# Norm steps and output projection spread over an attention group, token scaling on ScalarE, value and output weights multiplied on the chip

**Profiler page.** How to read it: one execution, slowest core, us unless ns; L and a number is a source line. 1 busy time by engine, 2 the same in 40 slices (tenths; PEclk the granted TensorE clock), 3 DMA queues, 4 the chain that set the end, 5 groups by cost and what they waited for, 6 DMA issues and landing times.

```text
span 849.9 us, 10524 instructions
## 1 busy us (share of the span) xinstructions
PE 804.0 (95%) x3606; PEld 441.6 (52%) x3606; DVE 505.1 (59%) x753; ACT 386.7 (45%) x781; POOL 431.4 (51%) x226
## 2 busy tenths in 40 slices
PE   5999899999999999999999899999989999989996
PEld 3688444444445544444454344445434443767774
DVE  4247676766765686766747776675685743522223
ACT  2424244555553454555426355452444454334442
POOL 5100057657558463757557757645474778204341
PEclk9999899999999999999999999999998999999999
DMA  9520052020130202021500000000000004333315
GB/s 292 134 100 1 27 241 100 1 101 25 75 121 1 100 1 100 0 101 48 167 0 26 13 7 1 1 2 0 7 7 13 1 1 169 146 101 100 112 57 174
DMA packets 15301, 56.85 MB, mean 67 GB/s; under 512 B 2577, under 2 KB 8977, under 8 KB 14449
## 3 DMA queue, kind: packets, MB, share of 16 engines
q1 hardware_dynamic: 12992, 50.00, 17.4%
q0 software_dynamic: 2256, 6.18, 2.0%
HBM read 48.88 MB, written 26.12 MB: 88 GB/s over the span
## 4 chain that ended last, share of the span: by engine, by line
PE 86%; DVE 8%; ACT 3%; issue 1%; DMA 0%; POOL 0%; ACTq 0%
PE ps L488 22%; PE ps L473 14%; PE ps L476 10%; PE ps L518 9%; PE ps L883 4%; PE ps L670 3%; PE ps L504 3%; PE ps L906 3%; DVE mxp L1334 3%; PE ps L578 2%; ACT big L964 2%; PE ps L532 2%; PE ps L800 1%; DVE big L1452 1%; PE ps L645 1%
## 5 line engine op out<-in xcount | busy, mean ns | idle before, releaser
L964 ACT ACTIVATE big<-ps 128x512 f32<-128x512 f32 (+1 forms) x416 | 225.7, 593 | 256.9 <-PE ps L476 253.5
L1334 DVE TENSOR_REDUCE mxp<-ps 128x1 f32<-128x804 f32 x256 | 246.2, 991 | 110.4 <-PE ps L520 109.8
L1213 POOL TENSOR_TENSOR big<-big 128x1024 f32<-128x1024 f32 x96 | 246.6, 2568 | 92.2 <-ACT big L964 87.0
L488 PE MATMUL ps<-big,kvn 128*64 128x512 f32 (+1 forms) x832 | 208.0, 619 | 0.0
L473 PE MATMUL ps<-arr 128*128 128x512 f32 (+1 forms) x416 | 187.5, 451 | 8.3 <-ACT big L964 8.3
L476 PE MATMUL ps<-arr 128*128 128x512 f32 (+1 forms) x416 | 166.1, 399 | 0.2 <-DMA arr<-mrow 0.2
L1209 POOL TENSOR_TENSOR big<-big 128x1024 f32<-128x1024 f32 x16 | 38.1, 2384 | 210.4 <-ACT big L964 210.4
L473 PEld LDWEIGHTS ps<-arr 128*128 128x128 f32 (+1 forms) x416 | 77.1, 185 | 81.9 <-ACT big L964 41.8
L518 PE MATMUL ps<-arr 64*128 64x402 f32 x256 | 97.7, 425 | 15.5 <-DVE mxp L1334 13.5
L518 PEld LDWEIGHTS ps<-arr 64*128 64x128 f32 x256 | 42.7, 187 | 123.6 <-issue 84.8
L488 PEld LDWEIGHTS ps<-big,kvn 128*64 128x64 f32 (+1 forms) x832 | 50.8, 138 | 98.5 <-issue 78.7
(11 more groups left out here) (197 smaller groups left out, 846.4 us busy)
## 6 DMA issues: line engine op xcount, KB each, us to landing
sorted_x<-in_blank SPq DMA_DIRECT2D x16, 1032.0 KB, 6.8
wgu_sb<-in_wgu SPq DMA_DIRECT2D x1, 5632.0 KB, 18.3
big<-in_wdn SPq DMA_DIRECT2D x1, 4096.0 KB, 12.6
big<-sorted_x SPq DMA_DIRECT2D x31, 129.0 KB, 2.1
big<-in_wq SPq DMA_DIRECT2D x4, 512.0 KB, 19.0
big<-in_wo SPq DMA_DIRECT2D x4, 512.0 KB, 6.2
big<-placed_y SPq DMA_DIRECT2D x4, 512.0 KB, 5.4
sorted_x<-in_blank SPq DMA_DIRECT2D x1, 1935.0 KB, 14.4
```

The source lines that it names most:

```text
L488: last = mm(ps[64 * r:64 * r + 64, 2, :], kvn[0:m, (g // UNITS) % 2, kt, :], probs[0:m, n % 4, r * 512:r * 512 + 512], start=kt == 0, stop ...
L964: acts(probs[0:m, n % 4, half * 512:half * 512 + 512], ps[0:m, half, :], ACT.Exp).then_inc(s_exp, 1)
L1213: nc.gpsimd.tensor_tensor(accP, accP, probs[:, n % 4, :], ALU.add).then_inc(s_addP, 1)
L1334: V.reduce_max(mxp[:, t, half:half + 1], ps[:, 4 + 2 * half:6 + 2 * half, 0:CW], AX.XY).then_inc(s_mrd, 1)
```

**Old kernel.**

- median of 3 runs: 850.57 us (849.28 to 852.2)
- the profiled execution's own time: 851.67 us
- its span in the trace: 849.9 us
- mean granted clock of TensorE: 0.983
- TensorE busy: 804.0 us (95%)
- VectorE busy: 505.1 us (59%)
- ScalarE busy: 386.7 us (45%)
- GpSimd busy: 431.4 us (51%)

**Task.**

```python
x = x + attn(layernorm(x))     # x (4, 256, 256): 4 batches of 256 tokens, D = 256
x = x + xattn(layernorm(x), ctx)   # 16 heads, 1601 context rows of 64
x = x + ffn(layernorm(x))      # router: 2 of 16 experts, and a shared expert

def attn(h):                   # one head of 256
    q, k, v = split(h @ w_qkv.T + b_qkv)
    p = softmax(q @ k.T / 16)
    return (p @ v) @ w_out.T + b_out

def xattn(h, c):               # b 4, s 256, l 1601, heads 16
    q_big = einsum('bshk,hkq->bshq', (h @ Wq.T).reshape(b, s, 16, 128), w_kc_q)
    kv = rope(c)
    q_r = einsum('bshq,hqr->bhsr', q_big, W_qr)
    k_r = einsum('bld,hdr->bhlr', kv, W_kr)
    a = softmax(einsum('bhsr,bhlr->bhsl', q_r, k_r))
    ctx_lat = einsum('bhsd,hkd->bshk', einsum('bhsl,bld->bhsd', a, kv), w_kc_kv)
    return ctx_lat.reshape(b, s, 2048) @ Wo.T
```

**Patch.** The value projection `V` is gone: `VO` multiplies the value and output weights once, `C` applies the softmax to the normed tokens themselves, and `O` multiplies by the product; `BO` makes the bias row. The projection of a batch is split in two halves at `kt` 7 and 9 with the residual at 10; the norm runs in steps at `kt` 0, 2, 3 (ScalarE) and 8; the scaling of tokens is on ScalarE at `kt` 9 and 10 in the three norms inside the loop. One key copy of ScalarE and the difference of VectorE come one `kt` later. Routing steps are moved, the register loads of the first experts are put ahead of three shared-expert steps, and one last addition behind two others.

```diff
-        early = """LN1.0 LE1.0 F.0 F.1 LT1.0 LT1.1 LN1.1 F.2 LE1.1 F.3 QK.0 QK.1 QK.2 QK.3 LT1.2 V.0 LT1.3 S.0 V.1 S.1
-                   QK.4 QK.5 N.0 T.0 QK.6 N.1 T.1 C.0 QK.7 C.1 V.2 O.0 S.2 O.1 N.2 S.3 V.3 N.3 T.2 F.4 F.5 T.3 C.2
+        early = """LN1.0 LE1.0 VO.0 F.0 F.1 LT1.0 LT1.1 LN1.1 F.2 LE1.1 F.3 QK.0 QK.1 QK.2 QK.3 LT1.2 BO.0 LT1.3 S.0 S.1
+                   QK.4 QK.5 N.0 T.0 QK.6 N.1 T.1 C.0 QK.7 C.1 S.2 O.0 O.1 N.2 S.3 N.3 T.2 F.4 F.5 T.3 C.2
...
-        PROJECT_AT = 8
+        PROJECT_AT, RESIDUAL_AT = (7, 9), 10
+        STATS_AT, AGGR_AT, ESTIMATE_AT, NEWTON_AT, SCALE_AT = 0, 2, 3, 8, (9, 10)
-        TURN, LOGITS, TOP_0, TOP_1, SHIFT, ONEHOT, PICK_SUM, EXPS, WEIGHTS, RANK, HITS, SLOTS, SEEN = (
-            -3, 0, 1, 2, 5, 6, 7, 7, 8, 10, 11, 12, 13)
+        TURN, LOGITS, TOP_0, TOP_1, SHIFT, ONEHOT, PICK_SUM, EXPS, RANK, HITS, WEIGHTS, SLOTS, SEEN = (
+            -3, 0, 2, 3, 5, 5, 7, 7, 10, 11, 13, 13, 15)
...
+            load("wv", wv_sb[:, :, :], wv)
+            load("wout", wout_sb[:, :, :], wout)
             load("wkr", wkr_sb[:, :, :], wkr)
             load("wqr", wqr_sb[:, :, :], wqr)
-            load("wqkv", wqkv_sb[:, :, :], wqkv)
+            load("wqk", wqk_sb[:, :, :], wqk)
...
-                elif kind == "V":
-                    for t in range(2):
-                        tok = (2 * i + t) * P
+                elif kind == "VO":
+                    arrived(pe, "wv")
+                    arrived(pe, "wout")
+                    for m in range(KD):
                         for k in range(KD):
-                            last = mm(ps[:, bk, t * D:(t + 1) * D], hT[:, k, tok:tok + P], wqkv_sb[:, k, 2 * D:3 * D],
+                            last = mm(ps[:, bk, m * D:(m + 1) * D], wv_sb[:, k, m * P:(m + 1) * P], wout_sb[:, k, :],
                                       start=k == 0, stop=k == KD - 1)
+                elif kind == "BO":
+                    pe.wait_ge(loads["bias"], 48)
+                    for k in range(KD):
+                        last = mm(ps[:, bk, 0:D], bv_sb[:, k, :], wout_sb[:, k, :], start=k == 0, stop=k == KD - 1)
...
-                            last = mm(ps[:, bk, m * S:(m + 1) * S], v_sb[:, 2 * i + k, m * P:(m + 1) * P], prT[:, k, :],
+                            last = mm(ps[:, bk, m * S:(m + 1) * S], xn[:, i // 2, 2 * (i % 2) + k, m * P:(m + 1) * P], prT[:, k, :],
...
-                    if projects(g, kt):
+                    if projects(g) and kt in PROJECT_AT:
...
-                        project_context(g // UNITS - 1, 3)
+                        project_context(g // UNITS - 1, PROJECT_AT.index(kt), 3)
...
+            pe.wait_ge(s_tab, 1)
+            experts = [pe.value_load(tab[0:1, 0, t:t + 1], min_val=0, max_val=E - 1) for t in range(4)]
             shared_down(2)
             shared_down(3)
             shared_turn(4)
             shared_down(4)
-            pe.wait_ge(s_tab, 1)
-            experts = [pe.value_load(tab[0:1, 0, t:t + 1], min_val=0, max_val=E - 1) for t in range(4)]
...
+            def scale_tokens(b, t):
+                act.wait_ge(s_shift, b + 1)
+                ins = acts(xs[b][:, 0, t, 0:D], x_sb[:, 2 * b + t, :], ACT.Identity, bias=lnw[:, 1, t:t + 1], scale=lnw[:, 4, t:t + 1])
...
-                    if norms(g, kt):
+                    if norms(g) and kt == ESTIMATE_AT:
                         ln_estimate(4 + g // UNITS - 1)
+                    if norms(g) and kt in SCALE_AT:
+                        scale_tokens(g // UNITS - 1, SCALE_AT.index(kt))
+                    if prepares_keys(g, kt - 1):
+                        key_ones(g // UNITS + 1, KPREP_AT[g % UNITS, kt - 1])
...
+            def shift_tokens(b):
+                V.scalar_tensor_tensor(out=lnw[:, 1, 0:2], in0=mv[:, 0:2, 0], scalar=-1.0, in1=lnw[:, 4, 0:2],
+                                       op0=ALU.mult, op1=ALU.mult).then_inc(s_shift, 1)
...
-                    if prepares_keys(g, kt - 1):
-                        key_low(g // UNITS + 1, KPREP_AT[g % UNITS, kt - 1])
-                    if projects(g, kt):
+                    if prepares_keys(g, kt - 2):
+                        key_low(g // UNITS + 1, KPREP_AT[g % UNITS, kt - 2])
+                    if projects(g) and kt == RESIDUAL_AT:
                         residual(g // UNITS - 1, 3)
...
-                    if norms(g, kt):
-                        b = g // UNITS - 1
+                    b = g // UNITS - 1
+                    if norms(g) and kt == STATS_AT:
                         statistics(b)
+                    if norms(g) and kt == AGGR_AT:
+                        variance(b)
+                    if norms(g) and kt == NEWTON_AT:
                         newton(b)
-                        scale_tokens(b)
+                        shift_tokens(b)
...
-            shared_add(6)
             gather(0)
             gather(1)
+            shared_add(6)
             shared_add(7)
             gather(2)
             gather(3)
```

More of the change, by code:

```diff
@@ L56, with build @@
 EPS = 1e-5
-def build(nc, x, ctxk, rope, wqkv, bqk, bvo, wout, wq, wkcq, wqr, wkr, wkckv, wo, gate, wsgu, wsdn, wgu, wdn, late_c, blank, consts, out):
+def build(nc, x, ctxk, rope, wqk, wv, bqk, bv, bout, wout, wq, wkcq, wqr, wkr, wkckv, wo, gate, wsgu, wsdn, wgu, wdn, late_c, blank, consts, out):
     f32, f32r = mybir.dt.float32, mybir.dt.float32r
@@ L79, in build @@
         bqk_sb = sb("bqk_sb", [P, 4])
-        bvo_sb = sb("bvo_sb", [P, 2, D])
+        bo_sb = sb("bo_sb", [P, 2, D])
         gate_sb = sb("gate_sb", [P, KD * E])
@@ L97, in build @@
         wo_sb = part(7168, 11264, a=H)
-        wqkv_sb = part(11264, 12800, a=KD)
+        wqk_sb = part(11264, 12288, a=KD)
+        wv_sb = part(12288, 12800, a=KD)
         wout_sb = part(12800, 13312, a=KD)
-        v_sb = part(13312, 15360, a=TT)
+        wvo_sb = part(13312, 13824, a=KD)
+        bv_sb = part(13824, 14080, a=KD)
         pr = big[:, 15360:16384].rearrange("p (s q k) -> p s q k", s=2, q=2)
@@ L192, in arrived @@
             eng.wait_ge(loads[name], 16)
-        names = ["x0", "x1", "consts", "wqkv", "bias", "wout", "wkr", "wkckv", "wqr", "gate", "rope"]
+        names = ["x0", "x1", "consts", "wqk", "wv", "bias", "wout", "wkr", "wkckv", "wqr", "gate", "rope"]
         names += [f"wkcq{i}" for i in range(4)] + [f"wq{i}" for i in range(4)] + [f"wo{i}" for i in range(4)]
@@ L219, in build @@
         OTHER = ("LN1", "LN2", "LE1", "LE2", "QP", "M", "MX", "MT", "MR", "N")
-        evac_by = {"LT1": "act", "QK": "act", "V": "dve", "S": "act", "T": "act", "C": "dve", "O": "dve", "F": "act",
+        evac_by = {"LT1": "act", "QK": "act", "VO": "act", "BO": "dve", "S": "act", "T": "act", "C": "dve", "O": "dve", "F": "act",
                    "G": "act", "A": "act", "W": "act", "LT2": "act", "K": "dve"}
@@ L287, in build @@
         s_neg = sem("s_neg")
+        s_shift = sem("s_shift")
         s_hit = sem("s_hit")
@@ L314, in build, with norms @@
         s_out = sem("s_out")
-        PROJECT_AT = 8
+        PROJECT_AT, RESIDUAL_AT = (7, 9), 10
+        STATS_AT, AGGR_AT, ESTIMATE_AT, NEWTON_AT, SCALE_AT = 0, 2, 3, 8, (9, 10)
         LOGITS_AT = [KT * g + 8 for g in (2 * UNITS - 1, 3 * UNITS - 1, G - 2)]
-        TURN, LOGITS, TOP_0, TOP_1, SHIFT, ONEHOT, PICK_SUM, EXPS, WEIGHTS, RANK, HITS, SLOTS, SEEN = (
-            -3, 0, 1, 2, 5, 6, 7, 7, 8, 10, 11, 12, 13)
+        TURN, LOGITS, TOP_0, TOP_1, SHIFT, ONEHOT, PICK_SUM, EXPS, RANK, HITS, WEIGHTS, SLOTS, SEEN = (
+            -3, 0, 2, 3, 5, 5, 7, 7, 10, 11, 13, 13, 15)
         CENTER = 3 * UNITS + 1, 5
         SCATTER_AT = {2: 0, 6: 1, 10: 2, KT: 3}
-        def norms(g, kt):
-            return g >= UNITS and g % UNITS == 1 and kt == 7
+        def norms(g):
+            return g >= UNITS and g % UNITS == 1
         def routes(g, kt, step):
@@ L336, in build, with projects @@
         assert sum(CHUNKS) == NCHUNK
-        def projects(g, kt):
-            return g and g % UNITS == 0 and kt == PROJECT_AT
+        def projects(g):
+            return g and g % UNITS == 0
         def chunks_beside(kt):
@@ L378, in _ @@
             sp.dma_start(iota[:, :, :], consts[:, P:2 * P].rearrange("p (t e) -> p t e", t=TT)).then_inc(loads["consts"], 16)
+            load("wv", wv_sb[:, :, :], wv)
+            load("wout", wout_sb[:, :, :], wout)
             load("wkr", wkr_sb[:, :, :], wkr)
             load("wqr", wqr_sb[:, :, :], wqr)
-            load("wqkv", wqkv_sb[:, :, :], wqkv)
+            load("wqk", wqk_sb[:, :, :], wqk)
             load("x1", x_sb[:, 4:8, :], x[:, 4:8, :])
             sp.dma_start(bqk_sb[:, :], bqk).then_inc(loads["bias"], 16)
-            sp.dma_start(bvo_sb[:, :, :], bvo).then_inc(loads["bias"], 16)
-            load("wout", wout_sb[:, :, :], wout)
+            sp.dma_start(bv_sb[:, :, :], bv).then_inc(loads["bias"], 16)
+            sp.dma_start(bo_sb[:, 0, :], bout).then_inc(loads["bias"], 16)
             sp.dma_start(kraw[:, :, :], ctxk[0]).then_inc(ld_ctx, 16)
@@ L574, in _ @@
```

(65 more changed lines are left out.)

**Predicted.** The prediction took TensorE to bound the kernel through the attention loop. Savings of 13 + 3 + 4 + 1 = 21 us from 850.6 gave 829.6, rounded to 830 us, range 821 to 841.

**Outcome.** Change in run time: -3.4%.

The changed kernel takes 822.72 us (median of five, 822.42 to 828.19); the kernel before, beside it, 850.68 us (849.28 to 852.38). The ratio is 0.9656, 95% interval 0.962 to 0.9693.

What follows compares the result with a forecast made beforehand.

Steps and rivals of the forecast that it cites:

- The norms: Three norms in the attention loop: scaling moved to ScalarE, the rest in small pieces, 4.3 us back at each, 13 us.
- Projection and routing: Output projections and routing steps in the loop: projection keeps its multiplications, 3 us saved in all around them, later key copies included.
- The start: Before the loop: four value projections go (6.9 us); bias row, weight product, bared softmax latency and two loads leave 4 us.
- The end: Last additions and the earlier register loads: about 1 us saved.
- The way to end slower: ScalarE's scalings and split key copies delay exponentials, TensorE runs dry, 2.4 us per norm and key group; about 860 us; slower 0.03.

**Why the prediction was right, and where it missed.**

A group is the stretch of attention from one query projection to the next; the norm of a batch lies in groups 5, 9 and 13, its output projection in groups 4, 8 and 12. Clocks are TensorE's granted clock, as a share of its full speed.

**The result.** The forecast was 830 us (821 to 841); the kernel takes 822.7 us against 850.7. The main cause is one mechanism at two places: some VectorE operations (the token scaling, and products and corrections with both inputs in the on-chip memory) had to wait for the end of GpSimd additions of 2.4 us, then TensorE for VectorE's maxima, and in four of the five groups of the kernel before where this happened TensorE then ran at a lower clock. The change took these operations out of the way. At the norms that is 13.6 us, about half of the gain: in two kernels with the norm's steps in one piece, which differ only in the engine of the token scaling, the three norm groups took 40.6, 42.0 and 40.6 us with it on VectorE and 36.3, 36.5 and 36.5 us with it on ScalarE. At the routing it is a product of four elements, 5.3 us of the gain by difference: with the step that holds it put back alone, groups 8 and 12 take 3.6 and 5.3 us more. Splitting the output projection gives 2.3 us. No run put the scaling on VectorE at a place where GpSimd never adds; that it then costs little rests on the halves that met no addition and took 0.40 us.

**The norms, 13 us expected: right in size, and half right in the reason.** The prediction took the scaling's 2.78 us and TensorE's wait of 2.42 us from the trace, and credited the move to ScalarE and the spreading into small pieces together. Only the move counts. With the steps in one piece and the scaling on ScalarE the three norm groups took 36.3, 36.5 and 36.5 us, against 35.8, 36.2 and 37.5 us in the changed kernel; with the steps spread and the scaling on VectorE they took 40.1, 40.2 and 39.0, and the stretches behind them 6.6 us more. Of the loss in that kernel a part is not the scaling's: a VectorE addition in front of it came behind a GpSimd addition too and took 3.3, 2.6 and 2.3 us, where it takes 1.2 alone. The price of the scaling was not its work, 0.41 us an operation, but the wait for GpSimd. The Trainium skill states this in "SBUF — State Buffer", section "Who interferes with whom": VectorE and GpSimd share one pair of ports to the memory, as an exclusive lock for the whole instruction; VectorE needs the pair in its 2-port modes and, against a GpSimd instruction that reads the memory, with two inputs there; ScalarE never waits. The traces agree: a scaling on VectorE that met an addition took 2.52 us and ended 0.15 us behind it, one that met none 0.40 us, and the six on ScalarE took 0.60 us each, three of which ran partly beside an addition.

**Projection and routing, 3 us expected: the term that was mis-sized, 7.6 us.** The prediction took 1.0 us around the first projection and had no row for the later two groups, which took 47.1 and 45.5 us where the first took 43.5. Splitting the projection gives 2.3 us (groups of 43.5 to 43.7 us with a whole one, 42.8 to 42.9 with a split one). The rest of the saving, 5.3 us, goes to the weights step, a reciprocal and a product of four elements a partition; put back alone into the changed kernel it costs more than that, 8.9 us. The difference is the clock in group 12: the kernel before had the same wait of 1.8 us there, but a granted clock of 1.00 behind it; the run with the step put back had ten microseconds at a mean of 0.66. The step stood ahead of the reciprocal of the attention sums and pushed the second operation of that reciprocal (L1368) under a GpSimd addition. In the kernel before it took 2.29 us in groups 8 and 12 and 0.80 in the other groups up to 13, and both numbers stood in its trace (min/median/max ns):

```profile
L1368 DVE SCALAR_TENSOR_TENSOR big<-big x16: 692/803/2291, 152.8 to 720.7; 128x512 f32<-128x512 f32 x16
```

**The start, 4 us expected: the steps are there, their value stays open.** The forecast was that four value projections go, that the weight product runs while TensorE has nothing else, and that less work uncovers waits of the softmax. The weight product did run at 7.5 us, in front of work that began at 9.0 us before, and a wait for the softmax came up, 1.7 us in all. The first query projection came 3.8 us earlier (76.7 to 72.9 us) in the profiled execution, but 1.65 us of that is one and the same work, the first 16 multiplications of the query and key projection, which took 7.13 us and not 8.78. By the second, 0.45 us was left: between 70 and 95 us the granted clock was 0.67 there and 0.86 before. With the same instructions up to there, the run with the weights step put back had 1.00 in this stretch and came to the second projection at 93.8 us, not 101.7. The four other executions of the changed kernel were 5.6 us shorter than the profiled one at a higher mean clock (0.996 against 0.984). That their 5.6 us lie in this stretch is inferred from the runs' clocks, as they have no trace. With them the front is worth some 6 us (the kernel with the old start and the whole projection, at its fastest, points to some 5), and this and the routing term make up most of the 7 us by which the forecast was high. The traces alone do not settle it. Six profiled executions have the new start, with the same instructions: they came to the first query projection at 70.8 to 76.4 us and to the second at 93.5 to 103.0. The two with the old start came to them at 76.7 and 76.4, and at 102.2 and 102.9 us.

**The end, 1 us expected: 0.94 us.** TensorE's idle time at the register loads fell from 1.35 to 0.73 us; the rest was not taken apart.

**The way to end slower** (ScalarE's scalings and key copies delay the exponentials) did not come about: TensorE's idle time for ScalarE's exponentials was 8.3 us before and 6.3 us after. The scalings took 0.60 us each, and ScalarE is busy 47% of the span.

**What to carry to other kernels.**

When a short VectorE operation has a maximum far above its median, look at what GpSimd runs beside it before moving anything: if both ends coincide, the operation waits. Spreading it did not help here, while another engine did it for 0.6 us. The smallest step, four elements here, can cost a group 3.6 to 5.3 us if it moves the next one behind a long GpSimd operation. Price a stall of TensorE as the wait and the low clock that follows, here 1.8 us and 0 to 3.4 us, not the same each time.

**What the runs showed of the hardware.**

- Which VectorE operations waited: a scaling of 128x256 (one tensor in the on-chip memory, 0.40 to 2.52 us), products, additions and corrections with both inputs there (128x2, 0.16 to 1.50 us; 128x4, 0.17 to 0.86 us; 128x512, 0.69 to 2.29 us; 128x1024, 1.21 to 3.43 us). Which did not: the maxima, which read the accumulators, took 0.99 us beside an addition of GpSimd and without one; a product with only one input on-chip took 0.69 us beside one; the norm's statistics, from and to the on-chip memory, took 0.41 to 0.43 us each beside one and without; so did a reciprocal of 128x2, with 0.15 to 0.17 us.
- Who starts first goes first: a correction that started 0.40 us ahead of an addition took 0.80 us and the addition 2.65 in place of 2.38. With both at nearly the same time the order of the records does not tell: a scaling whose record starts 0.02 us ahead of the addition's took 2.52 us. In the changed kernel's last norm group an addition of VectorE started 0.03 us behind GpSimd's and took 3.43 us, and TensorE waited 1.9 us. This is what is left there, 37.5 us where the other two norm groups take 35.8 and 36.2. All four traces with the steps spread and the scaling on ScalarE have these 3.43 us; the one with the steps in one piece does not, and its last norm group took 36.5 us.

```profile
618.91 5.66 POOL L1238 TENSOR_TENSOR big<-big 128x1024 f32<-128x1024 f32 x2 [1.35 <-ACT big L975]
618.94 3.43 DVE L1385 TENSOR_TENSOR big<-big 128x1024 f32<-128x1024 f32 x1
```

- The same wait need not lower the clock: in group 12 of the kernel before nothing followed it (first), in group 8 it did (second):

```profile
580.00:585.00 5.00, 5.00 (x26) 2.52 (x25) 3.13 (x5) 1.44 (x3) 2.37 (x1) 1.00 0.00 0
...
420.00:425.00 5.00, 5.00 (x20) 2.04 (x19) 2.71 (x3) 1.08 (x2) 3.98 (x2) 0.66 0.02 3
```

- The same instructions can get a different clock. From 70 to 95 us, the changed kernel (first) and the run with the weights step put back (second), which differ only later. The second reached the second query projection 8.0 us earlier:

```profile
70.00:95.00 25.00, 23.08 (x113) 17.40 (x112) 14.13 (x29) 8.16 (x16) 0.00 (x0) 0.67 0.00 1
```

```profile
70.00:95.00 25.00, 20.68 (x140) 14.21 (x139) 19.87 (x35) 9.19 (x17) 0.00 (x0) 1.00 0.00 1
```

In the 30 us ahead of it both had 28.29 us of TensorE busy and a granted clock of 0.94. The two levels are 1.2 and 2.4 GHz; part of the first stretch ran at the lower one.
